# A second layer of a graph network's edge network, half of it in three rounded pieces, and another order of work on ScalarE

## The chip, the core and the metric

One core of a Trainium2 chip runs the whole kernel. It has TensorE for matmuls (PE in the profile), VectorE (DVE), ScalarE (ACT), GpSimd (POOL) and SyncE (SP), which here only issues transfers. Each engine works through its own list of instructions in order and meets the others at semaphores. The metric is the time of one execution on the device in microseconds; less is better.

## What is computed

A layer of a graph network with 6250 nodes of 256 features and 206250 edges, sorted by their destination. Cut to what matters:

```python
h = relu(layernorm(x))                                  # 6250 x 256
e = relu(raw @ W_e1.T + b_e1) @ W_e2.T + b_e2           # raw: 206250 x 64
gated = e * (clip(edge_attr[:, 0:1], 0, 1) + 0.01)
edge_emb = gated @ W_le.T + b_le
msg = relu(h[src] + edge_emb)                           # 206250 x 256
aggr = segment_sum(msg, dst)                            # 6250 x 256
g = (h + aggr) @ W_g1.T + b_g1
out = x + relu(layernorm(g) * ln_g + ln_b) @ W_g2.T + b_g2
```

`W_e2` and `W_le` have nothing nonlinear between them, so the kernel multiplies them once, at its start, into one 256 x 256 matrix `wc`. What remains per edge is a first layer (64 to 256 hidden features), a relu, and a second layer (256 to 256).

## The kernel before

**Units.** Edges are handled in 403 units of 512 (four tiles of 128). Seven units form a group that writes into one window of 128 destination nodes. There are 58 groups and 49 node tiles; a node tile's own two layers are worked into the units of a later group in small steps.

**One unit, by engine.** All numbers below are lines of the profile.

- The raw edge features come by a transfer that SyncE issues for two units at once (416). ScalarE rounds them to the short float format fp32r (`raw_high`, 422), VectorE takes what the rounding lost (`raw_low`, 427).
- TensorE, `first_layer(u)` (806, 807): for each half k of the hidden features one matmul with the rounded part and one with the rest, 512 columns wide, into bank `LA[k]`. There is one `LA` pair, so this waits until the hidden values of the unit before have been read out of it.
- ScalarE, `hidden_high(u)` (589): relu of both halves of `LA` into `hh`, which has two buffers. It waits for the second layer of unit u-2, which read that buffer.
- TensorE, `second_layer(u)` (828): per tile of 128 edges, two fp32 matmuls of 256 columns (half 0 and half 1 of the hidden features) onto a bank `LB` that ScalarE has filled with the bias (`seed`, 594). The trace shows an fp32 matmul as two records, each with its own weight load. The four tiles go in two pairs q; after each pair the semaphore `r_l2` goes up.
- GpSimd, line 578: four indirect transfers a unit that gather `h[src]` into `hx`. It runs at most three units ahead of the second layer.
- VectorE, `total(u, q)` (676): result times gate plus `hx`, in place in the bank.
- ScalarE, `message_high(u, q)` (601): relu of it, rounded, into `mhl`. VectorE, `message_low(u)` (686): what that rounding lost.
- VectorE, `onehot(u)` (665): a 0/1 matrix of edge against node of the window. TensorE, `segment(u)` (844): four matmuls with it, 512 columns wide, sum the messages by node.
- `seed(u)` waits until `message_low(u-2)` has read the bank that it overwrites.

**The order on each engine is written out by hand.** TensorE: `second_layer(u)`, `first_layer(u+2)`, `segment(u-1)`, then in some units of a group a step for a node tile (860, 861, 868, 874, 875) or for the window (851). ScalarE in turn u:

```python
raw_high(eng, u + 3); hidden_high(u + 1)      # then lift(t) where u % 7 == 6
seed(u + 1)
message_high(u, 0); message_high(u, 1)        # then window_out, root(t)
```

VectorE in turn u: `raw_low(u+3)`, `onehot(u+1)`, node steps, `total(u, 0)`, `total(u, 1)`, `message_low(u)`, more node steps.

Of the kernel before, what the change touches and what calls it, by code (L numbers as in the profile page):

```python
# [50 lines left out]
def gnn(nc, x, src, dst, src_m, dst_m, pol_m, pol, first, attrT, attr_m, W_e1T, b_e1, b_e1r, W_e2, b_e2, W_leT, b_le,  # L51
        W_g1T, b_g1, ln_g, ln_b, W_g2T, b_g2, out):
    ctx = ExitStack()
    with ctx:
# [15 lines left out]
        w1r = sb("w1r", [P, 2, D], F32R)  # L70
        c2r = sb("c2r", [P, D], F32R)
# [22 lines left out]
        def setup(c):  # L94
# [90 lines left out]
            def vector(eng):  # L185
                eng.wait_ge(s_io, 2)
                eng.tensor_scalar(iota[:, :], iota_i[:, :], -1.0, None, ALU.mult)
                yield
                eng.wait_ge(s_w, 16 * len(loads))
                eng.wait_ge(s_m, 6)  # L190
                eng.tensor_copy(w1r[0:F, 0, :], w1[0:F, :])
                eng.tensor_copy(w1r[F:P, 1, :], w1[F:P, :])
                eng.tensor_copy(w1r[0:1, 1, :], btmp[0:1, :])
                link(eng, eng.tensor_copy(btmr[32:33, :], btmp[32:33, :]))
                yield
                eng.tensor_tensor(w1r[F:P, 0, :], w1[F:P, :], w1r[F:P, 1, :].bitcast(F32), ALU.subtract)
                eng.tensor_tensor(w1r[32:33, 1, :], btmp[32:33, :], btmr[32:33, :].bitcast(F32),
                                  ALU.subtract).then_inc(s_wt, 1)
                yield
                eng.wait_ge(s_c, 1)  # L200
                eng.tensor_copy(wc[:, :, :], bank[0][:, :].rearrange("p (k n) -> p k n", k=2))
                link(eng, eng.tensor_copy(c2[:, :], bank[1][:, 0:D]))
                yield
                link(eng, eng.tensor_copy(c2r[0:1, :], c2[0:1, :]))
                eng.tensor_tensor(c2r[32:33, :], c2[0:1, :], c2r[0:1, :].bitcast(F32),
                                  ALU.subtract).then_inc(s_wt, 1)
                yield
# [257 lines left out]
        def edge_path():  # L465
            with ExitStack() as c:
# [6 lines left out]
                hh = sb("hh", [P, 2, 2, 512], F32, c)  # L473
# [8 lines left out]
                r_hh = sem("r_hh", c)  # L482
                r_l2 = sem("r_l2", c)
# [99 lines left out]
                def _(eng):  # L583
                    def hidden_high(u):
                        if u >= 2:
                            eng.wait_ge(r_l2, 2 * (u - 2) + 2)
                        for k in range(2):
                            eng.wait_ge(r_l1, 2 * u + k + 1)
                            eng.activation(hh[:, u % 2, k, :], LA[k][:, :], ACT.Relu).then_inc(r_hh, 1)  # L589
# [44 lines left out]
                    raw_high(eng, 2)  # L634
                    eng.wait_ge(s_wt, 2)
                    for u in range(UNITS):
                        if u + 3 < UNITS:
                            raw_high(eng, u + 3)
                        if u + 1 < UNITS:
                            hidden_high(u + 1)  # L640
# [3 lines left out]
                        if 1 <= u < UNITS - 1:  # L644
                            seed(u + 1)
# [4 lines left out]
                        if u % GU == 4 and t is not None:  # L650
                            root(t)
                    root(NT - 3)
# [8 lines left out]
                def _(eng):  # L661
                    def onehot(u):
# [85 lines left out]
                    raw_low(eng, 2)  # L748
                    eng.wait_ge(s_sl, 1)
                    onehot(0)  # L750
                    for u in range(UNITS):
# [12 lines left out]
                        total(u, 1)  # L764
                        if u % GU == 0 and u // GU - 2 in TILE_AFTER:
# [29 lines left out]
                def _(eng):  # L795
                    c2w = c2r[:, :].rearrange("p (a n) -> p a n", a=1).broadcast_to([P, 2, D])

                    def first_layer(u):
# [4 lines left out]
                        for k in range(2):  # L803
                            if u >= 1:
                                eng.wait_ge(r_hh, 2 * (u - 1) + k + 1)
# [4 lines left out]
                    def second_layer(u):  # L810

                        eng.wait_ge(r_hh, 2 * u + 2)
# [4 lines left out]
                        for q in range(2):  # L817
# [6 lines left out]
                            for j in range(2):  # L824
                                o = LB[(2 * u + q) % 4][:, D * j:D * j + D]
                                e0 = (2 * q + j) * P
                                for k in range(2):
                                    last = eng.matmul(o, hh[:, u % 2, k, e0:e0 + P], wc[:, k, :],  # L828
                                                      start=False, stop=(j == 1 and k == 1), skip_group_check=seeded)
# [405 lines left out]
```

## Time and profile before

| | |
|---|---|
| Time, three runs | 2513.7 us median, 2510.11 to 2513.79 |
| The profiled execution | 2513.11 us |
| Its span on the core | 2511.3 us |
| Transfers | 349.07 MB, mean 139 GB/s |
| Matmul records of lines 828 / 844 / 806 / 807 | 6448 / 1612 / 806 / 806 |

The span is that of one execution recorded by the profiler; the time around it is 1.8 us. In all views TensorE has two rows, PE for matmuls and PEld for weight loads, which overlap. A record's busy time includes the drain of a matmul, so the cost of one in a stream is the distance between two starts. "Idle" is the time in which an engine had nothing running before an instruction, and "<-" names what released it. "remote" stands where the profile shows no release that fits, "issue" where it shows no wait.

### The profile page before, as it was taken

The page shows a single profiled execution, that of the slowest core. Times are in us where ns is not written, and L with a number is a line of the kernel's source. Part 1 is how long each engine was busy: PE and PEld are TensorE (multiplying, and loading weights), DVE is VectorE, ACT ScalarE, POOL GpSimd, SP SyncE. Part 2 cuts the span into 40 slices and gives each one's busy share as a digit, 9 for nine tenths or more (in the row PEclk, how much of TensorE's full clock was granted, in tenths as well). Part 3 has the DMA queues.
Part 4 walks back from the last instruction along what each step waited for, and adds up shares of the span by engine and source line. Part 5 has one row for each costly group of instructions (what it writes and reads, how often), then busy time and mean ns, then how long its engine had stood idle before and what let it go on. Part 6 is the DMA issues. An engine that isn't in the chain of part 4 may idle for free.

```text
span 2511.3 us, 34919 instructions
## 1 busy us (share of the span) xinstructions
PE 2341.1 (93%) x10492; PEld 1943.9 (77%) x10492; DVE 1903.7 (76%) x3747; ACT 1587.0 (63%) x3112; POOL 1646.0 (66%) x1679
## 2 busy tenths in 40 slices
PE   5799999999999999999999999999999999999997
PEld 4677887778787778877887787877877778787876
DVE  7677777777777777777777777777777777777776
ACT  7566666666666666666666666666666666666664
POOL 6666666666666666676666666666666666666663
PEclk9999999999999999999999999999999999999999
DMA  9444444444444444444444444444444444444441
GB/s 317 128 130 130 138 142 132 137 135 142 135 139 132 130 145 139 135 136 141 137 135 132 145 135 138 133 137 132 144 133 138 136 139 137 137 134 137 139 141 58
DMA packets 136343, 349.07 MB, mean 139 GB/s; under 512 B 32018, under 2 KB 58324, under 8 KB 136148
## 3 DMA queue, kind: packets, MB, share of 16 engines
q0 software_dynamic: 77376, 211.39, 29.2%
q1 hardware_dynamic: 58772, 135.37, 15.6%
q8 instruction: 86, 1.41, 0.2%
q14 instruction: 109, 0.89, 0.1%
HBM read 333.82 MB, written 12.82 MB: 138 GB/s over the span
## 4 chain that ended last, share of the span: by engine, by line
PE 55%; DVE 22%; issue 9%; another core or an unknown queue 8%; ACT 4%; POOL 1%; DMA 1%; DVEq 0%; ACTq 0%; SPq 0%; POOLq 0%
PE bank L828 32%; PE bank L844 10%; DVE bank L676 9%; DVE mhl L686 6%; PE bank L806 6%; PE bank L807 5%; DVE oh L665 3%; DVE rlo L427 3%; PE bank L875 1%; POOL x_sba L371 1%; ACT rhi L422 1%; PE bank L861 1%; ACT hh L589 1%; ACT mhl L601 1%
## 5 line engine op out<-in xcount | busy, mean ns | idle before, releaser
L578 POOL DMA_INDIRECT hx<-gather_table,sidx x1612 | 1607.0, 997 | 820.0 <-issue 402.2
L828 PE MATMUL bank<-wc,hh 128*128 128x256 f32 x6448 | 1464.3, 379 | 4.1 <-issue 3.8
L828 PEld LDWEIGHTS bank<-wc,hh 128*128 128x128 f32 x6448 | 1217.0, 190 | 180.5 <-issue 11.3
L601 ACT ACTIVATE mhl<-bank 128x512 fp32r<-128x512 f32 x806 | 482.3, 599 | 832.0 <-DVE bank L676 645.9
L676 DVE SCALAR_TENSOR_TENSOR bank<-bank,gt,hx 128x256 f32<-128x256 f32 x1612 | 681.4, 484 | 372.0 <-remote 294.5
L686 DVE SCALAR_TENSOR_TENSOR mhl<-bank,mhl 128x512 fp32r<-128x512 f32 x806 | 549.5, 689 | 25.4 <-issue 1.8
L806 PE MATMUL bank<-rhi,w1r 128*128 128x512 f32 x806 | 379.3, 471 | 129.5 <-ACT hh L589 78.8
L589 ACT ACTIVATE hh<-bank 128x512 f32<-128x512 f32 x806 | 441.1, 600 | 37.4 <-remote 32.7
L594 ACT COPY bank<-c 128x512 f32<-128x512 f32 x802 | 450.5, 609 | 0.0
L844 PE MATMUL bank<-mhl,oh 128*128 128x512 f32 x1612 | 444.2, 397 | 0.5 <-DVE mhl L686 0.5
L665 DVE TENSOR_TENSOR oh<-iota,slot 128x512 fp32r<-128x512 f32 x403 | 279.3, 693 | 143.9 <-PE bank L844 76.1
L844 PEld LDWEIGHTS bank<-mhl,oh 128*128 128x128 f32 x1612 | 305.5, 190 | 72.1 <-DVE mhl L686 0.9
L806 PEld LDWEIGHTS bank<-rhi,w1r 128*128 128x128 f32 x806 | 152.2, 189 | 225.6 <-issue 186.0
L807 PE MATMUL bank<-rlo,w1r 128*128 128x512 f32 x806 | 319.0, 396 | 0.0
L427 DVE TENSOR_TENSOR rlo<-raw,rhi 64x512 fp32r<-64x512 f32 x403 | 279.1, 693 | 14.4 <-issue 2.1
L422 ACT CAST rhi<-raw 128x512 fp32r<-128x512 f32 x403 | 246.6, 613 | 0.0
L807 PEld LDWEIGHTS bank<-rlo,w1r 128*128 128x128 f32 x806 | 153.2, 190 | 16.4
L861 PE MATMUL bank<-wg,aggT 128*128 128x256 f32 x196 | 52.2, 390 | 0.0
L875 PE MATMUL bank<-wg,rt 128*128 128x256 f32 x196 | 50.2, 379 | 0.0
L622 ACT ACTIVATE rt<-bank,lnb,lng 128x128 f32<-128x128 f32 x98 | 40.0, 469 | 15.0 <-remote 10.4
L383 PE MATMUL bank<-ident,ha 128*128 128x128 f32 x98 | 22.2, 402 | 24.1 <-ACT ha L350 24.1
L371 POOL TENSOR_TENSOR x_sba<-ha,ble 128x256 f32<-128x256 f32 x49 | 36.4, 774 | 12.5 <-ACT ha L350 12.5
(93 smaller groups left out, 480.1 us busy)
## 6 DMA issues: line engine op xcount, KB each, us to landing
raw<-in_attr_m SPq DMA_DIRECT2D x202, 512.0 KB
hx<-gather_table,sidx POOLq DMA_INDIRECT x1612
x_sba<-in_x SPq DMA_DIRECT2D x12, 512.0 KB, 8.9
gather_table<-x_sba SPq DMA_DIRECT2D x12, 512.0 KB, 7.8
xt<-in_x SPq DMA_DIRECT2D x48, 128.0 KB
out<-xt SPq DMA_DIRECT2D x48, 128.0 KB
dst_i<-in_dst_m SPq DMA_DIRECT2D x1, 805.5 KB
sidx<-in_src_m SPq DMA_DIRECT2D x1, 805.5 KB
```

The source lines that it names most:

```text
L427: eng.tensor_tensor(rlo[F:P, u % NM, :], part(u)[F:P], rhi[F:P, u % NM, :].bitcast(F32), ALU.subtract).then_inc(r_rl, 1)
L578: eng.indirect_dma_start(out=hx[:, u % NX, j, :], out_offset=None, in_=tables, in_offset=bass.IndirectOffsetOnAxis(ap=sidx[:, t:t + 1], ax ...
L589: eng.activation(hh[:, u % 2, k, :], LA[k][:, :], ACT.Relu).then_inc(r_hh, 1)
L594: eng.copy(LB[(2 * u + q) % 4][:, :].rearrange("p (j n) -> p j n", j=2), c2[:, :].rearrange("p (a n) -> p a n", a=1).broadcast_to([P, 2, D ...
L601: eng.activation(mh[:, u % 2, 2 * q:2 * q + 2, :], LB[(2 * u + q) % 4][:, :].rearrange("p (j n) -> p j n", j=2), ACT.Relu).then_inc(r_mh, 1)
L665: eng.tensor_tensor(oh[:, u % 3, :, :], iota[:, :].rearrange("p (a n) -> p a n", a=1).broadcast_to([P, 4, P]), slot[:, 4 * u:4 * u + 4].re ...
L676: last = eng.scalar_tensor_tensor(out=b, in0=b, scalar=gt[:, t:t + 1], in1=hx[:, u % NX, 2 * q + j, :], op0=ALU.mult, op1=ALU.add)
L686: eng.scalar_tensor_tensor(out=ml[:, u % 2, 2 * q:2 * q + 2, :], in0=LB[(2 * u + q) % 4][:, :].rearrange("p (j n) -> p j n", j=2), scalar=0.0,
L806: eng.matmul(LA[k][:, :], w1r[:, 0, k * P:k * P + P], rhi[:, u % NM, :], start=True, stop=False)
L807: eng.matmul(LA[k][:, :], w1r[:, 1, k * P:k * P + P], rlo[:, u % NM, :], start=False, stop=True).then_inc(r_l1, 1)
L828: last = eng.matmul(o, hh[:, u % 2, k, e0:e0 + P], wc[:, k, :], start=False, stop=(j == 1 and k == 1), skip_group_check=seeded)
L844: last = eng.matmul(SG[g % 2][:, :].rearrange("p (i n) -> p i n", i=2), oh[:, u % 3, j, :], mhl[:, u % 2, j, :, :], start=(u % GU == 0 and ...
```

## The change

- The first half of the hidden features (k = 0) is now kept as a rounded part `hh` (ScalarE) and a rest `hl` (VectorE), both in fp32r; the second half stays fp32, in `hf` (ScalarE). The first half of `wc` gets a rounded part and a rest too, `wcr`, made in the setup.
- `second_layer` computes half 0 as three fp32r matmuls of 256 columns per tile: `hh` with the rounded weights, `hh` with their rest, `hl` with the rounded weights. The product of the two rests is left out. Half 1 stays one fp32 matmul.
- VectorE has a new step a unit, `hidden_low(u+2)`, behind `total(u, 1)`, that is behind both additions, and ahead of `message_low(u)`. It waits for `hh` of that unit.
- `first_layer(u)` waits for `hl` and `hf` of u-1, and `second_layer(u)` for both of u, by new semaphores.
- ScalarE's turn u is now: `lift(t)`, `hidden_high(u+2)`, both `message_high(u)`, `window_out`, `root(t)`, `raw_high(u+4)`, `seed(u+2)`. Two hidden steps stand ahead of the loop in place of one.

```diff
+        wcr = sb("wcr", [P, 2, D], F32R)
...
-                link(eng, eng.tensor_copy(c2r[0:1, :], c2[0:1, :]))
-                eng.tensor_tensor(c2r[32:33, :], c2[0:1, :], c2r[0:1, :].bitcast(F32),
+                eng.tensor_copy(c2r[0:1, :], c2[0:1, :])
+                link(eng, eng.tensor_copy(wcr[:, 0, :], wc[:, 0, :]))
+                eng.tensor_tensor(c2r[32:33, :], c2[0:1, :], c2r[0:1, :].bitcast(F32), ALU.subtract)
+                eng.tensor_tensor(wcr[:, 1, :], wc[:, 0, :], wcr[:, 0, :].bitcast(F32),
                                   ALU.subtract).then_inc(s_wt, 1)
...
-                hh = sb("hh", [P, 2, 2, 512], F32, c)
+                hh = sb("hh", [P, 2, 512], F32R, c)
+                hl = sb("hl", [P, 2, 512], F32R, c)
+                hf = sb("hf", [P, 2, 512], F32, c)
...
-                        for k in range(2):
-                            eng.wait_ge(r_l1, 2 * u + k + 1)
-                            eng.activation(hh[:, u % 2, k, :], LA[k][:, :], ACT.Relu).then_inc(r_hh, 1)
+                        eng.wait_ge(r_l1, 2 * u + 1)
+                        eng.activation(hh[:, u % 2, :], LA[0][:, :], ACT.Relu).then_inc(r_hh, 1)
+                        eng.wait_ge(r_l1, 2 * u + 2)
+                        eng.activation(hf[:, u % 2, :], LA[1][:, :], ACT.Relu).then_inc(r_hf, 1)
...
+                    raw_high(eng, 3)
+                    hidden_high(1)
                     eng.wait_ge(s_wt, 2)
                     for u in range(UNITS):
-                        if u + 3 < UNITS:
-                            raw_high(eng, u + 3)
-                        if u + 1 < UNITS:
-                            hidden_high(u + 1)
                         t = TILE_AFTER.get(u // GU - 1)
                         if u % GU == 6 and t is not None:
                             lift(t)
-                        if 1 <= u < UNITS - 1:
-                            seed(u + 1)
+                        if u + 2 < UNITS:
+                            hidden_high(u + 2)
                         message_high(u, 0)
                         message_high(u, 1)
...
+                        if u + 4 < UNITS:
+                            raw_high(eng, u + 4)
+                        if u + 2 < UNITS:
+                            seed(u + 2)
...
+                    def hidden_low(u):
+                        if u >= 2:
+                            eng.wait_ge(r_l2, 2 * (u - 2) + 2)
+                        eng.wait_ge(r_hh, u + 1)
+                        eng.scalar_tensor_tensor(out=hl[:, u % 2, :], in0=LA[0][:, :], scalar=0.0,
+                                                 in1=hh[:, u % 2, :].bitcast(F32),
+                                                 op0=ALU.max, op1=ALU.subtract).then_inc(r_hl, 1)
...
+                    hidden_low(0)
+                    hidden_low(1)
...
                         total(u, 1)
+                        if u + 2 < UNITS:
+                            hidden_low(u + 2)
...
-                                eng.wait_ge(r_hh, 2 * (u - 1) + k + 1)
+                                eng.wait_ge(r_hf if k else r_hl, u)
...
-                        eng.wait_ge(r_hh, 2 * u + 2)
+                        eng.wait_ge(r_hl, u + 1)
+                        eng.wait_ge(r_hf, u + 1)
...
-                                for k in range(2):
-                                    last = eng.matmul(o, hh[:, u % 2, k, e0:e0 + P], wc[:, k, :],
-                                                      start=False, stop=(j == 1 and k == 1), skip_group_check=seeded)
+                                eng.matmul(o, hh[:, u % 2, e0:e0 + P], wcr[:, 0, :], start=False, stop=False,
+                                           skip_group_check=seeded)
+                                eng.matmul(o, hh[:, u % 2, e0:e0 + P], wcr[:, 1, :], start=False, stop=False,
+                                           skip_group_check=seeded)
+                                eng.matmul(o, hl[:, u % 2, e0:e0 + P], wcr[:, 0, :], start=False, stop=False,
+                                           skip_group_check=seeded)
+                                last = eng.matmul(o, hf[:, u % 2, e0:e0 + P], wc[:, 1, :],
+                                                  start=False, stop=(j == 1), skip_group_check=seeded)
```

## Rows read from the trace of the kernel before

**Rows 1.** The page: busy time, TensorE's granted clock, the last chain by engine.
```profile
PE 2341.1 (93%) x10492; PEld 1943.9 (77%) x10492; DVE 1903.7 (76%) x3747; ACT 1587.0 (63%) x3112; POOL 1646.0 (66%) x1679
...
PEclk9999999999999999999999999999999999999999
...
PE 55%; DVE 22%; issue 9%; another core or an unknown queue 8%; ACT 4%; POOL 1%; DMA 1%; DVEq 0%; ACTq 0%; SPq 0%; POOLq 0%
```

**Rows 2.** 200 to 2000 us, line 828 alone, then all: length, busy by engine.
```profile
200.00:2000.00 1800.00, 1087.54 (x4789) 903.42 (x4788) 1.00 0.45 137
...
200.00:2000.00 1800.00, 1713.85 (x7699) 1424.31 (x7698) 1373.21 (x2656) 1147.06 (x2243) 1189.93 (x1196) 1.00 0.45 137
```

**Rows 3.** TensorE in order: start, length, line, count, idle before and its release.
```profile
1220.42 3.61 PE L828 MATMUL bank<-wc,hh 128*128 128x256 f32 x16
1225.28 0.47 PE L806 MATMUL bank<-rhi,w1r 128*128 128x512 f32 x1 [1.24 <-ACT hh L589]
...
1226.06 0.39 PE L807 MATMUL bank<-rlo,w1r 128*128 128x512 f32 x1
1226.29 1.10 PE L844 MATMUL bank<-mhl,oh 128*128 128x512 f32 x4
1227.23 0.28 PE L860 MATMUL bank<-g1r,onr 128*128 128x256 f32 x1
1227.35 1.03 PE L861 MATMUL bank<-wg,aggT 128*128 128x256 f32 x4
```

**Rows 4.** The page's groups: count, busy, mean ns of one, idle before and releaser.
```profile
L578 POOL DMA_INDIRECT hx<-gather_table,sidx x1612 | 1607.0, 997 | 820.0 <-issue 402.2
L828 PE MATMUL bank<-wc,hh 128*128 128x256 f32 x6448 | 1464.3, 379 | 4.1 <-issue 3.8
L828 PEld LDWEIGHTS bank<-wc,hh 128*128 128x128 f32 x6448 | 1217.0, 190 | 180.5 <-issue 11.3
...
L676 DVE SCALAR_TENSOR_TENSOR bank<-bank,gt,hx 128x256 f32<-128x256 f32 x1612 | 681.4, 484 | 372.0 <-remote 294.5
L686 DVE SCALAR_TENSOR_TENSOR mhl<-bank,mhl 128x512 fp32r<-128x512 f32 x806 | 549.5, 689 | 25.4 <-issue 1.8
L806 PE MATMUL bank<-rhi,w1r 128*128 128x512 f32 x806 | 379.3, 471 | 129.5 <-ACT hh L589 78.8
```

**Rows 5.** VectorE's addition, then ScalarE, ahead of the wait in rows 3.
```profile
1222.55 0.88 DVE L676 SCALAR_TENSOR_TENSOR bank<-bank,gt,hx 128x256 f32<-128x256 f32 x2 [0.60 <-PE bank L828]
...
1223.53 0.60 ACT L601 ACTIVATE mhl<-bank 128x512 fp32r<-128x512 f32 x1 [0.89 <-DVE bank L676]
1224.03 0.61 ACT L422 CAST rhi<-raw 128x512 fp32r<-128x512 f32 x1
1224.53 1.09 ACT L589 ACTIVATE hh<-bank 128x512 f32<-128x512 f32 x2
```

**Rows 6.** All engines, 680 to 690 us: a unit whose completion reaches the others late.
```profile
680.60 3.62 PE L828 MATMUL bank<-wc,hh 128*128 128x256 f32 x16
...
683.41 1.10 POOL L578 DMA_INDIRECT hx<-gather_table,sidx  x1 [0.30 <-issue]
...
685.86 0.88 DVE L676 SCALAR_TENSOR_TENSOR bank<-bank,gt,hx 128x256 f32<-128x256 f32 x2 [1.83 <-remote]
...
686.67 0.95 POOL L578 DMA_INDIRECT hx<-gather_table,sidx  x1 [2.16 <-remote]
...
687.55 1.46 DVE L686 SCALAR_TENSOR_TENSOR mhl<-bank,mhl 128x512 fp32r<-128x512 f32 x2
...
687.92 0.95 POOL L578 DMA_INDIRECT hx<-gather_table,sidx  x1 [0.30 <-issue]
```

**Rows 7.** A rounded 256-column matmul, the weight load after it, the next matmul.
```profile
1203.29 0.28 PE L874 MATMUL bank<-g2r,onr 128*128 128x256 f32 x1
1203.30 0.74 PEld L875 LDWEIGHTS bank<-wg,rt 128*128 128x128 f32 x4
1203.41 1.03 PE L875 MATMUL bank<-wg,rt 128*128 128x256 f32 x4
```

More of the change, by code:

```diff
@@ L482, in edge_path @@
                 r_hh = sem("r_hh", c)
+                r_hf = sem("r_hf", c)
+                r_hl = sem("r_hl", c)
                 r_l2 = sem("r_l2", c)
```

## The prediction

> **What bounds the kernel now.** The first view to read is the page's head and its chain of waits [rows 1]. TensorE is busy 93% of the span, its clock is at full speed nearly throughout, and the chain that ended last lies 55% on TensorE and 22% on VectorE. So TensorE leads, but not alone: somewhere it is held. The second view is a long quiet stretch, 200 to 2000 us [rows 2]. It holds 4789 second-layer matmul records, 16 to a unit of 512 edges, so 299.3 units pass in 1800 us: 6.014 us a unit. VectorE is busy 1373.21 us there, 4.59 us a unit; ScalarE 3.83.
>
> The third view is TensorE in order of time [rows 3]. One unit is: 16 second-layer records in 3.61 us; two pairs of first-layer matmuls; four segment matmuls in 1.10 us; every few units a node step. Starts, not durations, give the cost, because a record's end includes its drain. Second layer: (3.61 - 0.38) / 15 = 0.216 us a record. Segment sum: (1.10 - 0.39) / 3 = 0.237; a first-layer one that doesn't wait 0.23 (1226.06 to 1226.29); I take 0.233. A unit needs 16 x 0.216 + 8 x 0.233 = 5.32 us. Node steps of a tile are 8 plain fp32 records at 0.216, two rounded ones at 0.12 and four transposes at some 0.11, 2.4 us, in six units of seven at most: 0.33 a unit. Sum 5.65. The 0.36 missing from 6.014 is waiting, and the groups say where: 129.5 us of idle before the first-layer matmul of line 806, 0.32 a unit, and hardly any before line 828 [rows 4]. In [rows 3] it is 1.24 us, released by ScalarE's hidden activation (line 589).
>
> Why that activation is late stands in [rows 5]: VectorE adds at 1222.55, ScalarE's second message activation follows at 1223.53, then the raw copy, and only then the two hidden activations at 1224.53. TensorE stands until 1225.28. In program order the hidden activation of the next unit stands behind the messages of this one, and these behind VectorE's addition. The addition itself is often late for a reason the records don't name: in [rows 6] the 16 matmuls of a unit begin at 680.60 and are over at 684.22, yet VectorE, idle 1.83 us, starts its addition at 685.86, released by "remote", and GpSimd is let go in the same instant after 2.16 us. Of 372.0 us idle before the additions, 294.5 are of this kind [rows 4]. TensorE's completions can reach the others some 1.6 to 3.4 us after its matmuls seem done.
>
> **The change part by part.**
> Second layer, TensorE: of each unit's 16 records, 8 (features of half 0) go, 8 x 0.216 = 1.73 us. In their place come 4 x 3 = 12 rounded matmuls of 256 columns. The trace has such a matmul once or twice a node tile, never three in a row. Its pitch: line 874 starts at 1203.29, the next matmul at 1203.41, with that one's weight load begun at 1203.30, inside the gap [rows 7]; line 860 to 861 the same, 1227.23 to 1227.35 [rows 3]. I take 0.12. Lower end: half the pitch of a 512-column one, 0.116. Upper end: the whole 0.19 us that a weight load lasts [rows 4, 7], if a load could not hide behind so short a matmul. At 0.12: 12 x 0.12 = 1.44, a gain of 0.29 us a unit, x 403 = 115 us. At 0.116: 135 us. At 0.19: 2.28, a loss of 0.55 a unit, 223 us.
>
> A rule of the Trainium skill speaks against the 0.12. "TensorE: Matmul & The Clock Gate", Part 3, says that a weight load overlaps a running matmul only where the row groups differ, and all loads here are full height; the section on LDWEIGHTS gives a 128-column load 107 ns. By that a piece would cost some 107 + 107 ns, an estimate from that page, and the sum would turn into a loss of 0.84 us a unit, 339 us. The trace disagrees: the load lies inside the 0.12.
>
> VectorE: one more operation a unit, the low part (line 427's form of two inputs, but one of them in PSUM, so like line 686: 0.689 us). Behind another operation that reads PSUM its start overlaps the end before, 549.5 / 806 = 0.68 against 0.689 is what the groups show [rows 4]; bounds 0.60 (start to start as with the additions, whose 484 ns come every 0.39 to 0.42) and 0.69. VectorE's need rises from 4.59 to 5.19 to 5.28 us a unit. It is covered while TensorE needs more: 5.65 - 0.29 = 5.36. The cover is 0.08 to 0.17 us, so VectorE is all but a second bound. In the old cadence the same 0.69 would cost nothing, since VectorE idled 1.4 us a unit.
>
> ScalarE: the same two hidden activations, one now to a rounded and one to an fp32 buffer, 0.60 us each: 3.83 of 5.4 us, no bound. GpSimd: 997 ns an issue and 0.3 between, 4 x 1.3 = 5.2 us a unit [rows 4, 6]. It is covered, by 0.16 us. Some issues take longer (1.10 at 683.41), but beside line 686, whose inputs are one in PSUM and one in SBUF as the new step's are, one takes its 0.95 (687.92), so I add nothing [rows 6]. The setup's rounding of the combined weights and its difference, two operations of under 0.9 us, lie among VectorE's setup work: at most 1 to 2 us, taken as 1.
>
> The new order: hidden activations now run two units ahead, in front of the messages; the raw copy and the seeds follow behind. The first layer of unit u+2 then waits for the hidden values of u+1, made one turn earlier. They were due some 3.3 us after the end of the second layer of u-1 (additions 0.9, message 0.6, raw copy 0.5, two activations 1.1, signals between them 0.2 [rows 5]), against a need at 5.65; now they wait for the first layer alone, so the activations come about 1.9 and the low part 2.5 us after it. So the wait before line 806 loses its cause, up to 0.36 us a unit, 143 us. What is late next: the segment sum and the seeds, behind VectorE's message low parts. Message activations now queue on ScalarE behind the hidden activations of u+2, and those wait for the first layer of u+2; behind a message wait the seeds for the second layer of u+2, two units on. From the end of the second layer: first layer 0.5 and 0.4, two activations, two messages (0.5 to 0.6 each), last low part 0.7, seeds 1.1: some 5 us, and if the completion is late by 1.6, 6.6; available are two units less one second layer, 2 x 5.36 - 3.2 = 7.5. With VectorE at 97 to 98% of TensorE's need, what it idles in one unit it can't make up. I put 0.18 us a unit back, half of the wait that is there now, 73 us.
>
> Sum: 2513 (the profiled execution; it stands 0.6 us under the median, 2513.7) - 115 - 143 + 73 + 1 = 2329 us. The parts outside the loop (some 87 us: 2511.3 - 403 x 6.014) stay.
>
> **The rivals.**
> Floor: nothing new is late, 2513 - 115 - 143 = 2255. For it: slack of a microsecond or more in most units. Against it: three engines within 3% of one another.
> Old wait, new place: the completions that come late now come late again, the segment sum or the seeds stand where line 806 stood, and only the matmuls' own gain is left: 2513 - 115 = 2398, spread 2370 to 2470.
> Slower, VectorE as the bound: the 372.0 us idle before the additions, 0.92 a unit, are forced by late completions and not by TensorE's pace. VectorE's 5.28 + 0.92 = 6.20 us a unit, 0.19 over 6.014, x 403 = +75: 2588. It decides from an idle time of 6.014 - 5.28 = 0.73 us a unit. Against it: VectorE would have a backlog to work on while it waits, which it lacks now.
> Slower, pieces held by their weight loads: at 0.19 a piece TensorE needs 6.20; with no waits +0.19, with the 0.18 back +0.37 a unit: 2589 to 2662. By the rule of the Trainium skill's page "TensorE: Matmul & The Clock Gate" (Part 3) it would be more still. Against it: the two rows of 0.12.
> That the change doesn't do what it says, so that hidden activations aren't earlier, is the second rival's number, 2398.
>
> **How the numbers follow.** Forecast (2270 to 2370) 0.43; floor (below 2270) 0.12; old wait in a new place (2370 to 2470) 0.20; between that and no change 0.06; no change within 0.2% (5 us, about what can be told apart here) 0.02; VectorE as the bound 0.12; loads 0.05. The likeliest is 2329. To hold 8 in 10 the range leaves out the slower cases and the last bit under no change: 2250 to 2475. Faster 0.81, same 0.02, slower 0.17.
>
> **What would show it.** Rounded second-layer matmuls 0.12 us apart; the idle before line 806's successor close to nothing; VectorE busy above 90%; the idle before the additions below 0.4 us a unit; a unit of 5.5 to 5.6 us. What would make it wrong: pieces at 0.144 (1.73 / 12) or more, where their gain ends, or VectorE idle above 0.73 us a unit.

## The result, and the profile after

The changed kernel takes 2527.48 us (median of 8 runs, 2523.06 to 2528.83) against 2513.25 us (8 runs). The ratio is 1.0058, with a 95% interval of 1.0048 to 1.0069: it is slower by 0.6%, where 2329 was forecast, and outside the range of 2250 to 2475. The span of the profiled execution is 2521.6 us.

The page's busy line and the last chain by engine, changed kernel, beside [rows 1]:

```profile
PE 2289.7 (91%) x12104; PEld 1903.5 (75%) x12104; DVE 2097.9 (83%) x4152; ACT 1621.0 (64%) x3112; POOL 1686.4 (67%) x1679
...
DVE 35%; PE 25%; issue 17%; another core or an unknown queue 12%; ACT 9%; POOL 1%; DVEq 1%; DMA 0%; ACTq 0%; SPq 0%
```

TensorE is less busy, in spite of more records, and its share of the chain has fallen from 55% to 25%. No engine has taken its place: 29% of the chain is "issue" or a release that the profile can't name.

The same stretch as in [rows 2], first line 856 (the fp32 matmuls of half 1, 8 records a unit), then all:

```profile
200.00:2000.00 1800.00, 715.32 (x2382) 368.11 (x2383) 1.00 0.44 136
...
200.00:2000.00 1800.00, 1665.05 (x8860) 1387.98 (x8861) 1513.40 (x2949) 1168.97 (x2237) 1219.67 (x1193) 1.00 0.44 136
```

2382 / 8 = 297.8 units in 1800 us are 6.045 us a unit, against 6.014. VectorE is busy 1513.40 / 297.8 = 5.08 us of them.

The groups that answer to [rows 4] (the addition is line 694 now, the hidden activation of half 0 line 595, the first layer line 828):

```profile
L694 DVE SCALAR_TENSOR_TENSOR bank<-bank,gt,hx 128x256 f32<-128x256 f32 x1612 | 680.8, 483 | 274.4 <-remote 171.2
...
L595 ACT ACTIVATE hh<-bank 128x512 fp32r<-128x512 f32 x403 | 239.6, 595 | 521.5 <-remote 474.0
...
L828 PE MATMUL bank<-rhi,w1r 128*128 128x512 f32 x806 | 382.7, 475 | 61.5 <-DVE hl L676 51.8
```

The wait before the first layer is halved, 129.5 to 61.5 us, as the new order was to do. But ScalarE now stands 521.5 us before the hidden activation, 474.0 of them with no release to be seen. One such place, all engines in order of time:

```profile
1221.93 0.40 PE L829 MATMUL bank<-rlo,w1r 128*128 128x512 f32 x1
...
1223.09 0.28 PE L850 MATMUL bank<-wcr,hh 128*128 128x256 f32 x1
...
1223.21 0.28 PE L852 MATMUL bank<-wcr,hh 128*128 128x256 f32 x1
...
1223.33 0.28 PE L854 MATMUL bank<-wcr,hl 128*128 128x256 f32 x1
...
1223.44 0.59 PE L856 MATMUL bank<-wc,hf 128*128 128x256 f32 x2
...
1225.77 0.89 DVE L694 SCALAR_TENSOR_TENSOR bank<-bank,gt,hx 128x256 f32<-128x256 f32 x2 [1.67 <-PE bank L856]
...
1225.87 0.60 ACT L595 ACTIVATE hh<-bank 128x512 fp32r<-128x512 f32 x1 [2.86 <-remote]
1226.36 0.59 ACT L597 ACTIVATE hf<-bank 128x512 f32<-128x512 f32 x1
...
1226.84 1.09 ACT L609 ACTIVATE mhl<-bank 128x512 fp32r<-128x512 f32 x2
1227.38 0.19 PEld L828 LDWEIGHTS bank<-rhi,w1r 128*128 128x128 f32 x1 [1.40 <-issue]
1227.41 0.47 PE L828 MATMUL bank<-rhi,w1r 128*128 128x512 f32 x1 [1.02 <-DVE hl L676]
```

The first layer's last matmul is over at 1222.33. ScalarE, idle, takes up its result at 1225.87, 3.5 us later, in the same tenth of a microsecond in which VectorE is let go. Both messages stand behind it on ScalarE, and the low message parts and the seeds behind these. The next first layer waits for the low hidden part (1227.41). It is the lateness of [rows 6] at another place. The trace's records of the semaphores say the same: four completions of TensorE, of the first layer, the second layer and the segment sum, are recorded within 0.15 us, from 1225.74 to 1225.89. The three rounded matmuls start 0.12 us apart (1223.09, 1223.21, 1223.33, 1223.44).

### The profile page after: what moved, and what is told of

Same layout as the page of the kernel before. It is cut to its first block, busy times and chain, and to the rows that moved or that the text cites. A ratio compares the mean times of both kernels' runs of the same rounds, so it can differ in the third digit from the quotient of the medians.

```text
span 2521.6 us, 38948 instructions
## 1 busy us (share of the span) xinstructions
PE 2289.7 (91%) x12104; PEld 1903.5 (75%) x12104; DVE 2097.9 (83%) x4152; ACT 1621.0 (64%) x3112; POOL 1686.4 (67%) x1679
## 3 DMA queue, kind: packets, MB, share of 16 engines
q0 software_dynamic: 77376, 211.39, 28.5%
## 4 chain that ended last, share of the span: by engine, by line
DVE 35%; PE 25%; issue 17%; another core or an unknown queue 12%; ACT 9%; POOL 1%; DVEq 1%; DMA 0%; ACTq 0%; SPq 0%
DVE bank L694 12%; DVE mhl L704 9%; PE bank L856 8%; DVE oh L683 6%; DVE rlo L430 5%; PE bank L872 4%; ACT bank L602 3%; PE bank L852 2%; PE bank L850 2%; PE bank L854 2%; ACT mhl L609 2%; PE bank L828 2%; PE bank L829 2%; DVE hl L676 2%
## 5 line engine op out<-in xcount | busy, mean ns | idle before, releaser
L585 POOL DMA_INDIRECT hx<-gather_table,sidx x1612 | 1647.9, 1022 | 790.4 <-issue 394.1
L856 PE MATMUL bank<-wc,hf 128*128 128x256 f32 x3224 | 968.3, 381 | 22.8 <-issue 22.6
L694 DVE SCALAR_TENSOR_TENSOR bank<-bank,gt,hx 128x256 f32<-128x256 f32 x1612 | 680.8, 483 | 274.4 <-remote 171.2
L850 PE MATMUL bank<-wcr,hh 128*128 128x256 f32 x1612 | 706.8, 438 | 6.8 <-issue 5.8
L595 ACT ACTIVATE hh<-bank 128x512 fp32r<-128x512 f32 x403 | 239.6, 595 | 521.5 <-remote 474.0
L704 DVE SCALAR_TENSOR_TENSOR mhl<-bank,mhl 128x512 fp32r<-128x512 f32 x806 | 516.1, 681 | 41.9 <-ACT mhl L609 23.2
L856 PEld LDWEIGHTS bank<-wc,hf 128*128 128x128 f32 x3224 | 498.3, 190 | 35.9 <-issue 35.1
L854 PE MATMUL bank<-wcr,hl 128*128 128x256 f32 x1612 | 454.2, 282 | 15.6 <-issue 15.1
L852 PE MATMUL bank<-wcr,hh 128*128 128x256 f32 x1612 | 455.2, 282 | 11.6 <-issue 10.5
L828 PE MATMUL bank<-rhi,w1r 128*128 128x512 f32 x806 | 382.7, 475 | 61.5 <-DVE hl L676 51.8
L850 PEld LDWEIGHTS bank<-wcr,hh 128*128 128x128 f32 x1612 | 307.0, 190 | 62.6 <-issue 18.9
L852 PEld LDWEIGHTS bank<-wcr,hh 128*128 128x128 f32 x1612 | 307.7, 191 | 58.3 <-issue 15.3
L854 PEld LDWEIGHTS bank<-wcr,hl 128*128 128x128 f32 x1612 | 305.3, 189 | 19.6 <-issue 19.3
L676 DVE SCALAR_TENSOR_TENSOR hl<-bank,hh 128x512 fp32r<-128x512 f32 x403 | 275.0, 682 | 13.3 <-ACT hh L595 11.5
```

The source lines that it names most:

```text
L585: eng.indirect_dma_start(out=hx[:, u % NX, j, :], out_offset=None, in_=tables, in_offset=bass.IndirectOffsetOnAxis(ap=sidx[:, t:t + 1], ax ...
L694: last = eng.scalar_tensor_tensor(out=b, in0=b, scalar=gt[:, t:t + 1], in1=hx[:, u % NX, 2 * q + j, :], op0=ALU.mult, op1=ALU.add)
L704: eng.scalar_tensor_tensor(out=ml[:, u % 2, 2 * q:2 * q + 2, :], in0=LB[(2 * u + q) % 4][:, :].rearrange("p (j n) -> p j n", j=2), scalar=0.0,
L828: eng.matmul(LA[k][:, :], w1r[:, 0, k * P:k * P + P], rhi[:, u % NM, :], start=True, stop=False)
L850: eng.matmul(o, hh[:, u % 2, e0:e0 + P], wcr[:, 0, :], start=False, stop=False, skip_group_check=seeded)
L852: eng.matmul(o, hh[:, u % 2, e0:e0 + P], wcr[:, 1, :], start=False, stop=False, skip_group_check=seeded)
```

## The experiments

Every ratio below is to runs of the kernel before on the same chip in the same session. On two of the five occasions that kernel took about 2550 us in place of 2513, so ratios are the fairer comparison among kernels with all gathers. The kernels without them did not move with it: the kernel before takes 2338.81 and 2335.24 us without its gathers, beside 2514.59 and 2548.51 with them. Their ratios are therefore compared within one occasion, or taken as uncertain by 1.4% (0.9297 against 0.9167).

**The order on ScalarE, and each half alone.** First the messages back in front of the hidden activations:

```diff
+                        message_high(u, 0)
+                        message_high(u, 1)
                         if u + 2 < UNITS:
                             hidden_high(u + 2)
-                        message_high(u, 0)
-                        message_high(u, 1)
```

> The changed kernel, but in ScalarE's turn the two message activations stand ahead of the hidden activations of u+2 again. Theory 1 (the messages are held up behind hidden activations that wait for the first layer's late completion, 474.0 us of idle before the hidden activation in the changed kernel): ScalarE's idle before the hidden activation no longer delays VectorE's message low parts; the time falls by 1 to 4% against the changed kernel, to 2430 to 2500. Theory 2 (VectorE's additional operation is what costs, the order is innocent): unchanged within 0.3%, about 2527, or slower, since the low hidden part on VectorE now stands behind hidden activations that come later.

2688.83 us, ratio 1.0699 (1.0681 to 1.0717). Theory 1 is missed; theory 2 had "or slower" for the reason that the trace shows, but no such size. The groups of VectorE's low hidden part and of its additions:

```profile
L676 DVE SCALAR_TENSOR_TENSOR hl<-bank,hh 128x512 fp32r<-128x512 f32 x403 | 278.7, 691 | 521.2 <-ACT hh L595 230.8 <-issue 205.1 <-PE bank L856 85.4
...
L694 DVE SCALAR_TENSOR_TENSOR bank<-bank,gt,hx 128x256 f32<-128x256 f32 x1612 | 672.0, 482 | 3.7 <-PE bank L856 2.0 <-issue 0.9 <-remote 0.8
```

The low part now waits 521.2 us, the largest part of it for an activation that comes later, with the low message parts behind it: two things were changed at once. There is a second thing to see: this kernel has all 1612 gathers and full work on every engine, and hardly a wait for an unnamed release is left, 0.8 us before the additions, 0.7 before the hidden activations and 26.7 before the gathers. It is slow by its own order rather than by late signals, as far as its records show.

So the low hidden part was also put behind the low message parts:

```diff
-                        if u + 2 < UNITS:
-                            hidden_low(u + 2)
...
                         message_low(u)
+                        if u + 2 < UNITS:
+                            hidden_low(u + 2)
```

> As the kernel with the messages first (2688.83 us), but VectorE's low hidden part stands behind the message low parts in place of ahead of them. Theory 1, mended (with the messages first the time went into VectorE's low hidden part, which waited 521 us for the hidden activation and kept the message low parts behind it): 2400 to 2520, under the changed kernel. If the messages' place behind the hidden activations costs nothing: 2520 or more.

2539.23 us, ratio 1.0103 (1.0080 to 1.0126): no better than the changed kernel's 1.0058; the 2400 to 2520 of theory 1 is missed. The place of the messages is not the cause by itself.

The kernel before with ScalarE's new order alone (the lines of the change's ScalarE loop, fp32 throughout):

> The kernel before with ScalarE's new order alone; the second layer stays wholly fp32 and VectorE has no new operation. Theory 1 (the new order puts the messages behind late first-layer completions): it gains little or loses, 2500 to 2560. Theory 2 (VectorE's load is what costs): the wait of 0.32 us a unit before the first layer goes and nothing takes its place, 2513 less 70 to 143, so 2370 to 2445.

2517.47 us, ratio 1.0032 (1.0016 to 1.0047). The wait before the first layer is all but gone, for no gain in time. ScalarE, which in the kernel before stood 37.4 us before its hidden activations, now stands 605.7:

```profile
L589 ACT ACTIVATE hh<-bank 128x512 f32<-128x512 f32 x806 | 441.8, 593 | 605.7 <-remote 471.3 <-PE bank L809 108.8 <-issue 15.1
L808 PE MATMUL bank<-rhi,w1r 128*128 128x512 f32 x806 | 393.1, 488 | 16.3 <-ACT hh L589 12.6 <-issue 2.5 <-DVE rlo L427 0.8
```

The pieces alone (ScalarE's old order, VectorE's low hidden part of u+1 behind `onehot(u + 1)`):

> The kernel before with the three rounded pieces alone: ScalarE keeps its old order, VectorE's low hidden part of u+1 stands ahead of the additions of u. If late signals set the pace in either order: within 2% of 2513, 2480 to 2560. If the new order of ScalarE is what took the gain back: 2513 - 115, about 2400.

2613.78 us, ratio 1.0234 (1.0208 to 1.0259). So the order costs 0.3% by itself; beside the pieces it mends part of what they cost in the old order. (The granted clock averaged 0.971 in the profiled execution of the pieces alone and 0.989 in that of the changed kernel, so a part of the difference may be the clock.) Neither half alone explains the missing gain.

**VectorE's new operation.** Without it, with TensorE's work unchanged (both layers then wait for the rounded part in place of the rest):

```diff
-                        if u + 2 < UNITS:
-                            hidden_low(u + 2)
...
-                                eng.matmul(o, hl[:, u % 2, e0:e0 + P], wcr[:, 0, :], start=False, stop=False,
+                                eng.matmul(o, hh[:, u % 2, e0:e0 + P], wcr[:, 0, :], start=False, stop=False,
```

> The changed kernel without VectorE's new operation: the third rounded matmul reads the rounded hidden part again in place of the rest, and the first layer waits for the rounded part. What it leaves out: the rest of half 0 of the hidden features. TensorE's work is the same. Theory 2 (VectorE's 0.69 us a unit, on the path of the message low parts, is what takes the gain back): 2527 less 0.3 to 0.6 us a unit, so 2290 to 2410. Theory 1 (late completions behind the order of ScalarE set the pace, VectorE's load matters little): 2480 to 2527.

2529.05 us, ratio 1.0055 (1.0038 to 1.0072), against 1.0058 with it. 403 operations of 0.68 us, 275 us of VectorE's time, cost nothing here. Theory 2 falls.

**Is it TensorE's queue that runs ahead?** The trace records semaphores too. Each record can be set beside the last end, ahead of it, of an instruction that raises it. In the changed kernel 360 of 735 records of the first layer and 213 of 687 of the second come over 1.5 us late (before: 293 of 669 and 233 of 679). ScalarE's and VectorE's own signals in the same trace are on time, 0.01 us in the median and at most one in each group over 1.5. There should be 806 records of either layer, and up to a sixth are missing, so the averages of 1.42 and 1.97 us that the expectations use are rough. I took it that the completions are held back while TensorE's instruction queue runs ahead, and made it wait for its own results one stage behind:

```diff
                         second_layer(u)
+                        eng.wait_ge(r_l2, 2 * u + 1)
                         if u + 2 < UNITS:
                             first_layer(u + 2)
+                        eng.wait_ge(r_l2, 2 * u + 2)
                         if u >= 1:
                             segment(u - 1)
+                        if u + 2 < UNITS:
+                            eng.wait_ge(r_l1, 2 * (u + 2) + 2)
```

> The changed kernel with three waits of TensorE on its own semaphores in each unit: ahead of the first layer for the first half of the second layer, ahead of the segment sum for the whole second layer, ahead of the next unit for the first layer. Nothing they wait for is later than one stage behind the queue. Theory 3 (completions reach the others only when TensorE's instruction queue stands at a wait; while it runs ahead they are held back, 2 us on average): the idle marked remote before hidden activations and additions falls from 474 and 171 us to under 100 in sum, and the time falls by 5% or more, to 2280 to 2400. Theory 4 (the matmuls themselves end later than the records say, so the signals are on time): the waits change nothing in the delay, and TensorE only loses what it ran ahead: same or up to 3% slower.

> The kernel before with the same three waits of TensorE on its own semaphores. Theory 3 (completions are held back while TensorE's queue runs ahead): the wait before the first layer (129.5 us) goes with its cause, 2380 to 2450. Theory 4 (signals are on time): 2513 or up to 3% slower.

2602.72 us, ratio 1.0360 (1.0333 to 1.0387), and 2555.51 us, ratio 1.0174 (1.0152 to 1.0197). The waits of the first one, changed kernel (engine, line, releaser: us in total, times, longest):

```profile
PEld bank L828 <- remote: 205.1, 82, 4.1
DVE bank L694 <- remote: 183.7, 114, 3.4
PE bank L828 <- remote: 172.2, 82, 3.7
...
ACT hh L595 <- remote: 50.7, 14, 7.4
```

The trace's semaphore behind line 828's waits is the second layer's: TensorE itself now stands 172.2 us for its own completions, up to 3.7 us at a time. Its queue is at a wait, and the second layer's come late all the same (209 of 688 over 1.5 us). The first layer's are late far less often, 33 of 725, and the unnamed wait before the hidden activations falls from 474.0 to 50.7 us. So the waits do change the lateness, but the gain that theory 3 forecast, 2280 to 2400, is missed by far. Theory 4, by which the matmuls themselves end later than their records say, had "same or up to 3% slower" for both: 3.0% against the changed kernel (1.0360 / 1.0058) and 1.7%. It isn't refuted. A part of the first loss may be TensorE's clock, granted at 0.970 in that profiled execution against 0.989.

**Is it the gathers?** No gathers after the first four units, in the changed kernel and in the one before:

```diff
-                        for j in range(4):
+                        for j in range(4 if u < NX else 0):
...
-                            eng.wait_ge(r_hx[t % (4 * NX)], 16 * (t // (4 * NX) + 1))
+                            eng.wait_ge(r_hx[t % (4 * NX)], 16)
```

> The changed kernel without the gathers of all units but the first four; the additions use what the buffers then hold. What it leaves out: 1596 of 1612 gathers, so GpSimd's issues and three fifths of the transfers. Theory 5 (TensorE's completions are late because transfers or GpSimd's descriptor work hold up the path of the signals): their mean delay, 1.97 us for the second layer and 1.73 us for the first, falls under 0.3 us and the time to 2250 to 2350. Theory 6 (the delay arises in TensorE's own stream): delays and time stay within 2%.

> The kernel before, with the same gathers left out. Theory 5: the mean delay of the second layer's completions falls from 1.42 us to under 0.3, the wait of 129.5 us before the first layer goes, 2370 to 2430. Theory 6: 2460 to 2513.

2219.98 us, ratio 0.8822 (0.8807 to 0.8838), and 2338.81 us, ratio 0.9297 (0.9282 to 0.9313). The changed kernel without gathers, 200 to 2000 us, and what is left of unnamed releases in its whole span:

```profile
200.00:2000.00 1800.00, 1800.00 (x10122) 1595.42 (x10120) 1727.61 (x3368) 1307.98 (x2556) 0.00 (x0) 1.00 0.18 57
```
```profile
ACT hh L595 <- PE bank L829: 381.1, 341, 6.0
...
ACT hh L595 <- remote: 8.2, 1, 8.2
...
DVE bank L694 <- remote: 6.2, 1, 6.2
```

TensorE is busy for all of 1800 us, with VectorE at 96% beside it, and 474.0 and 171.2 us of unnamed waits are 8.2 and 6.2. ScalarE still idles 381.1 us before its hidden activations, but now for a first layer that has just ended, and that costs nothing. Theory 5 holds as to the gathers; which part of them is open. Three kernels take it apart. A quarter of the rows, as many instructions:

```diff
-                            eng.indirect_dma_start(out=hx[:, u % NX, j, :], out_offset=None, in_=tables,
-                                                   in_offset=bass.IndirectOffsetOnAxis(ap=sidx[:, t:t + 1], axis=0)
+                            m = P if u < NX else 32
+                            eng.indirect_dma_start(out=hx[0:m, u % NX, j, :], out_offset=None, in_=tables,
+                                                   in_offset=bass.IndirectOffsetOnAxis(ap=sidx[0:m, t:t + 1], axis=0)
```

> The changed kernel with all gathers after the first four units cut to 32 of 128 rows; GpSimd issues as many of them as before. What it leaves out: three quarters of the gathered rows. Without gathers the changed kernel takes 2219.98 us. If the signals of TensorE are held up by the gathered data and their packets: most of the way there, 2220 to 2320. If GpSimd's descriptor work per issue holds them up: near the changed kernel, 2450 to 2530, as far as an issue lasts as long as before (1022 ns).

2570.26 us, ratio 1.0068 (1.0050 to 1.0087): three quarters of the rows less bring nothing. An issue still lasts 919 ns, against 1022. Then the same bytes by plain transfers, from GpSimd and from SyncE (there in a loop with the same two waits a unit):

```diff
-                            eng.indirect_dma_start(out=hx[:, u % NX, j, :], out_offset=None, in_=tables,
-                                                   in_offset=bass.IndirectOffsetOnAxis(ap=sidx[:, t:t + 1], axis=0)
-                                                   ).then_inc(r_hx[t % (4 * NX)], 16)
+                            r0 = (t * 37) % (NP - P)
+                            eng.dma_start(hx[:, u % NX, j, :], tables[r0:r0 + P, :]).then_inc(r_hx[t % (4 * NX)], 16)
```

> The changed kernel with each gather made a plain transfer of 128 rows that follow each other, still issued by GpSimd. What it leaves out: the choice of rows. If GpSimd's software descriptors as such do the harm: still 2450 or more. If it is the index-driven work: 2220 to 2320.

> The same plain transfers, of the same bytes, issued by SyncE; GpSimd is idle in the loop. What it leaves out: the choice of rows. If the transfers' data do the harm: 2450 or more. If GpSimd's part does it: 2220 to 2330.

2212.36 us, ratio 0.8666 (0.8651 to 0.8682), and 2211.19 us, ratio 0.8663 (0.8646 to 0.8680). With plain transfers from GpSimd, all 806 completions of either layer are recorded, 0.01 us late in the median, and at most one over 1.5. The page of the one from GpSimd, its queues and its gather group:

```profile
q0 software_dynamic: 77376, 211.39, 31.5%
q1 hardware_dynamic: 58772, 135.37, 18.4%
...
L586 POOL DMA_DIRECT2D hx<-gather_table x1612 | 855.3, 537 | 1268.3 <-PE bank L855 1045.2
```

The same queue, packets and bytes as in the changed kernel (77376 packets, 211.39 MB), and the harm is gone. It is neither the bytes nor the queue, but the index-driven instruction on GpSimd. A plain transfer also changes two other things. The kernel with 32 rows speaks against the scattered rows; the shorter issue (537 ns) was not tested apart. Half of them:

```diff
+                            if j % 2 == 0:
                                 eng.indirect_dma_start(...)      # as before
+                            else:
+                                eng.dma_start(hx[:, u % NX, j, :], tables[r0:r0 + P, :])...
```

> The changed kernel with every second gather index-driven and the others plain. What it leaves out: the choice of rows in half of them. If the cost goes by their number: half way between 2212 and 2527, 2340 to 2400. If any index-driven gather in a unit is enough: 2450 to 2530. If it takes a nearly unbroken row of them: under 2280.

2213.04 us, ratio 0.8684 (0.8669 to 0.8698). With 806 of them the kernel is as fast as with none, and at most one of the recorded completions of either layer is over 1.5 us late; with 1612 it is 14% slower by the times, 16% by the ratios. GpSimd in order of time, first that kernel, then the changed one:

```profile
1223.25 0.98 POOL L586 DMA_INDIRECT hx<-gather_table,sidx  x1 [1.80 <-DVE bank L698]
1224.22 0.58 POOL L591 DMA_DIRECT2D hx<-gather_table  x1
1225.10 0.99 POOL L586 DMA_INDIRECT hx<-gather_table,sidx  x1 [0.30 <-issue]
1226.09 0.57 POOL L591 DMA_DIRECT2D hx<-gather_table  x1
1228.23 0.98 POOL L586 DMA_INDIRECT hx<-gather_table,sidx  x1 [1.57 <-PE bank L860]
```
```profile
1226.48 0.94 POOL L585 DMA_INDIRECT hx<-gather_table,sidx  x1 [1.82 <-PE bank L856]
1227.73 0.95 POOL L585 DMA_INDIRECT hx<-gather_table,sidx  x1 [0.30 <-issue]
1228.98 0.95 POOL L585 DMA_INDIRECT hx<-gather_table,sidx  x1 [0.30 <-issue]
1230.24 1.22 POOL L585 DMA_INDIRECT hx<-gather_table,sidx  x1 [0.31 <-issue]
```

Two simple readings fail. GpSimd is not itself the bound: in the changed kernel four issues need 4 x (1.022 + 0.30) = 5.29 us of a unit of 6.045, and with 32 rows 4.88, for no gain. Nor does the share of its time in gathers decide: it is 58% of the span with 32 rows (1481.3 of 2566.8 us), where signals are late, and 61% in the slow kernel with the messages first (1640.6 of 2687.3), where few are: 4 of 608 recorded of the first layer and 17 of 628 of the second.

**What each half is worth when signals are on time.** With plain transfers from GpSimd: the kernel before, the pieces alone, the order alone.

> The kernel before with plain transfers of the same bytes from GpSimd in place of the gathers. What it leaves out: the choice of rows. Expected as without gathers at all, 2325 to 2345.

> Pieces alone (ScalarE's old order), plain transfers. If the pieces bring their 115 us by themselves once signals are on time: 2215 to 2235, like both halves together (2212). If ScalarE's new order is needed for it: 2260 to 2340.

> ScalarE's new order alone, plain transfers. TensorE is already busy 98% there in the old order, so nothing is left to gain: 2325 to 2345. If the order were worth the 143 us that the prediction gave it: about 2200.

| plain transfers | ScalarE's old order | new order |
|---|---|---|
| half 0 in fp32 | 2335.24 us, 0.9167 | 2332.24 us, 0.9153 |
| half 0 in pieces | 2267.17 us, 0.8898 | 2212.36 us, 0.8666 |

The order alone brings 3 us, the pieces alone 68, both 123. The two do belong together, once the signals are on time. (2212.36 is of the occasion before the other three; on theirs the kernel with half of the gathers took 2213.04. Without gathers, on a single occasion, both bring 2338.81 - 2219.98 = 119.)

**Does anything between the gathers help?** In the full computation, a one-element memset behind each gather, then a four-byte transfer behind the second gather of each unit, one to four gathers and not, as the expectation has it, to two:

```diff
+                            if t >= 1:
+                                eng.wait_ge(r_tick, t)
+                            eng.memset(tick[:, :], 0.0).then_inc(r_tick, 1)
```
```diff
+                            if j == 1:
+                                if u >= 1:
+                                    eng.wait_ge(r_tick, 16 * u)
+                                eng.dma_start(tick[:, :], tables[0:1, 0:1]).then_inc(r_tick, 16)
```

> The changed kernel in full, with a one-element memset on GpSimd behind every gather. If an unbroken sequence is the cause: 2220 to 2350. If the number of gathers or GpSimd's share of time in them is: 2500 to 2600.

> The changed kernel in full, with a four-byte plain transfer from GpSimd behind every second gather. GpSimd then needs some 5.2 + 0.5 us a unit, so at best 403 x 5.7 + 90 = 2390. If the unbroken sequence is the cause: 2350 to 2450. If not: 2500 to 2650.

2546.80 us, ratio 1.0131 (1.0110 to 1.0152), and 2496.32 us, ratio 0.9920 (0.9897 to 0.9944). The second, with the whole computation in it, is the fastest full kernel of the study: 0.8% under the kernel before, 1.4% under the changed one (0.9920 / 1.0058 = 0.986). Its hidden activations still wait long for no named release:

```profile
ACT hh L601 <- remote: 415.6, 133, 8.7
DVE bank L700 <- remote: 139.7, 113, 3.3
...
ACT hh L601 <- PE bank L835: 111.0, 84, 6.0
```

The unnamed part is smaller than 474.0 and 171.2 us, but with the named one ScalarE idles as long as before, so how far the harm is eased is not clear. An unbroken sequence is not the whole cause. Neither kernel tests it well, though: the memset takes 0.09 us within the gap of 0.3, so that gathers still start 1.25 us apart, and the transfer breaks one gap in four. How many such instructions, or what spacing of them, it takes stays open.

## Why the prediction was wrong, step by step

- **TensorE's price of the pieces: right.** 0.12 us a rounded matmul, three in a row too. The rule that was weighed against it, from the Trainium skill ("TensorE: Matmul & The Clock Gate", Part 3: loads overlap only with other row groups), is not borne out: full-height loads begin every 0.12 us, each under a matmul. The forecast was 115 us; TensorE's need a unit falls by 5.59 - 5.29 = 0.30 us (next item), 121 us. The pieces alone bring 68 of it with plain transfers, so the rest needs the new order. The rival of loads that hold the pieces, 0.05, is out.
- **TensorE's need: right to 1%.** 5.65 and 5.36 us a unit were worked out. Where TensorE never stands the units take 1800 / (1287 / 4) = 5.59 (before) and 1800 / (1360 / 4) = 5.29 (changed), by GpSimd's 1287 and 1360 transfers, four a unit, in that stretch.
- **VectorE's need: too high.** 5.19 to 5.28 was said, 5.08 measured. Its cover was 0.2 us, not 0.08 to 0.17, and without gathers TensorE still ran unbroken beside it.
- **The wait taken away, -143 us: right in place, wrong as a gain.** (0.36 x 403 is 145.) The wait before the first layer went from 129.5 to 61.5 us, and in the kernel with the new order alone to 16.3, for a time 0.3% longer. With plain transfers it is gone in the old order too (5.6 us before line 805, the first layer of the kernel before). So it was a symptom: its cause was the late completions, which the new order only made stand elsewhere.
- **The term that failed: 0.18 us a unit of waiting put back, 73 us.** It was 6.045 - 5.29 = 0.75 us a unit, 303 us. The prediction saw "remote" in [rows 4, 6], counted lateness as 1.6 us on a path with 7.5 us of room, and took no account of its coming in on two signals in turn: ScalarE's messages wait for the first layer's completion, and that comes late as well. At 1225.87 it was 3.5 us late. One such delay in place of the 1.6 takes its 6.6 us to 8.5, past the 7.5. (GpSimd was also not let go "in the same instant" as VectorE in [rows 6], but 0.8 us later.) Nor did it ask what makes signals late.
- **The rivals.** "VectorE as the bound" had chance 0.12 and is nearest in sign. Its point, more than 0.73 us of idle a unit, was passed: 6.045 - 5.08 = 0.96. But its mechanism is refuted, since without VectorE's new operation the time is the same. "Old wait, new place" named the mechanism that the order-only kernel shows, and gave it 2398, since it held that the matmuls' own gain would remain. It did not, because the cost of the gathers grew as well: the kernel before loses 1 - 0.9297 = 7.0% and the changed one 1.0058 - 0.8822 = 12.4%, by the kernels without gathers, which ran on one occasion. The 5.3% between them swallow the 4.8% gained (0.9297 - 0.8822).
- **GpSimd.** Held to be covered by 0.16 us, since an issue was no longer beside VectorE's new operation. At 1022 ns an issue it needs 5.29 us a unit, as much as TensorE, so that cover was nil; but the pace was neither's, and the unit was 0.75 us longer than both. What was missed is another thing: what GpSimd's gathers do to TensorE's signals was not thought of. Why the pieces make this worse, from 7.0 to 12.4%, is not shown. That GpSimd's gathers fill more of a shorter unit would fit, and so would the greater number of matmul records; neither was tried apart.

## What to carry to other kernels

Where an engine idles for a release that the profile can't name, though the producer's record ended microseconds before, find the cause of the late signal before the order of work is changed: here the new order alone only moved the wait from TensorE to ScalarE, for a ratio of 1.0032. Take such a suspect away whole (here the gathers, with the rest of the work kept) in the old kernel and in the new one: two runs told more than six arrangements of the same instructions. A gain that is right instruction by instruction can be worth nothing, as here, as long as the pace is set by a delay that it doesn't touch.

## What the runs showed of the hardware

- GpSimd's index-driven gathers, 1612 in 2.5 ms at 0.95 to 1.02 us each with 0.3 us between, make TensorE's completions reach ScalarE, VectorE, GpSimd and TensorE itself up to some 4 us late, several at once (1225.74 to 1225.89). ScalarE's and VectorE's own signals are not late in the same trace, 0.01 us in the median. As plain transfers on the same queue, of the same bytes, they don't: 0.8666 against 1.0058.
- It does not go by the rows (32 in place of 128: 1.0068) and not in proportion to the number (806 of 1612: 0.8684, as good as none). And it is not there in every kernel with all 1612: with the messages first few completions are late (17 of 628 of the second layer).
- Whether the matmuls themselves finish late or only their signals is not shown. The Trainium skill, "Perfetto Trace Analysis" (Tensor Engine Instruction), says that a matmul's recorded end is an estimate and that its semaphore goes up once PSUM has acknowledged the writes; no run here separates the two. That only TensorE's signals are late, and the kernels with self-waits, leave room for the first. The starts in the record keep their pitch of 0.12 and 0.22 us through such a delay.
- VectorE ran at 96% and TensorE at 100% of a stretch of 1800 us side by side, once nothing was late.
